# A recommender network on one core: the second group's visual input and projection are taken earlier, the user rows are transposed without padding, and part of the early softmax goes to GpSimd

**Profile.** One profiled execution on the slowest core, in us unless ns is written; L12 is line 12 of the kernel. 1 busy time (PEld: TensorE's weight loads), 2 busy tenths in 40 slices (PEclk: granted clock), 3 DMA queues, 4 the chain that ended last, 5 costly groups with the idle time before them and its releaser, 6 DMA issues.

```text
span 92.6 us, 1469 instructions
## 1 busy us (share of the span) xinstructions
PE 85.0 (92%) x490; PEld 70.4 (76%) x491; DVE 67.7 (73%) x185; ACT 49.4 (53%) x156; POOL 39.1 (42%) x44
## 2 busy tenths in 40 slices
PE   4989958999999999999999999999999999999900
PEld 1347636887998988898889888988898889888800
DVE  1449647999988998396739773977399985298971
ACT  5235497538589654674367436843684252940110
POOL 6475008778778777877778000000019520100000
PEclk9999999999999999999999999999999999999997
DMA  0999799999999999310100000000000000000000
GB/s 4 317 300 223 207 341 330 401 283 260 170 173 158 71 32 44 13 8 1 1 1 1 0 0 0 7 0 0 0 0 0 0 0 0 0 7 0 0 4 7
DMA packets 5289, 7.79 MB, mean 84 GB/s; under 512 B 1621, under 2 KB 2081, under 8 KB 5282
## 3 DMA queue, kind: packets, MB, share of 16 engines
q1 hardware_dynamic: 4258, 7.16, 22.7%
q0 software_dynamic: 1024, 0.54, 16.9%
HBM read 7.68 MB, written 0.02 MB: 83 GB/s over the span
## 4 chain that ended last, share of the span: by engine, by line
PE 68%; DVE 11%; DMA 7%; ACT 4%; SPq 4%; issue 3%; ACTq 0%; DVEq 0%
PE ps_l L772 12%; PE ps_l L775 12%; PE ps_l L774 12%; DMA w_raw<-w 7%; PE ps_xa L710 5%; PE ps_h L733 4%; DVE dot_sink L548 4%; PE ps_h L726 3%; PE ps_h L737 3%; PE ps_h L734 3%; PE ps_h L727 3%; DVE h_lo L530 2%; PE ps_fm L759 2%; PE ps_xa L718 2%; DVE dot_sink L688 2%
## 5 line engine op out<-in xcount | busy, mean ns | idle before, releaser
L548 DVE SCALAR_TENSOR_TENSOR dot_sink<-ps_l,out_b 128x512 f32<-128x512 f32 x24 | 15.6, 687 | 10.1 <-PE ps_l L775 10.1
L772 PE MATMUL ps_l<-w_hi,h_hi 128*128 128x512 f32 x56 | 22.2, 396 | 0.0
L775 PE MATMUL ps_l<-w_hi,h_lo 128*128 128x512 f32 x56 | 22.1, 395 | 0.0
L774 PE MATMUL ps_l<-w_lo,h_hi 128*128 128x512 f32 x56 | 22.1, 395 | 0.0
L285 POOL DMA_INDIRECT user_rows<-user_emb,emb_idx x16 | 17.1, 1069 | 11.0 <-DMA w_raw<-w 5.4
L300 POOL DMA_INDIRECT fm_rows<-fm_user,fm_idx x16 | 15.9, 992 | 4.9 <-issue 4.6
L775 PEld LDWEIGHTS ps_l<-w_hi,h_lo 128*128 128x128 f32 x56 | 10.5, 188 | 2.6
L774 PEld LDWEIGHTS ps_l<-w_lo,h_hi 128*128 128x128 f32 x56 | 10.5, 188 | 2.0
L772 PEld LDWEIGHTS ps_l<-w_hi,h_hi 128*128 128x128 f32 x56 | 10.5, 188 | 2.0
L530 DVE SCALAR_TENSOR_TENSOR h_lo<-ps_h,h_hi 128x512 fp32r<-128x512 f32 x16 | 10.4, 681 | 1.2 <-ACT h_hi L379 1.2
L347 ACT ACTIVATE xa_hi<-ps_xa 64x256 fp32r<-64x256 f32 x7 | 2.7, 381 | 15.6 <-PE ps_xa L710 15.5
(11 more groups left out here) (121 smaller groups left out, 172.2 us busy)
## 6 DMA issues: line engine op xcount, KB each, us to landing
vis_in<-visual SPq DMA_DIRECT2D x8, 256.0 KB, 9.3
lookup_in<-lookup_inputs SPq DMA_DIRECT2D x8, 256.0 KB, 9.6
w_raw<-w SPq DMA_DIRECT2D x4, 256.0 KB, 7.2
out_b<-out_rows SPq DMA_DIRECT2D x1, 768.0 KB, 8.6
fold_w_sb<-fold_w SPq DMA_DIRECT2D x1, 512.0 KB, 3.4
user_rows<-user_emb,emb_idx POOLq DMA_INDIRECT x16, 9.8
w_raw<-hidden_w SPq DMA_DIRECT2D x1, 256.0 KB, 5.4
fm_rows<-fm_user,fm_idx POOLq DMA_INDIRECT x16
```

Of the source, the lines that this page charges most:

```text
L548: last = nc.vector.scalar_tensor_tensor(out=dot_sink[:, tile % 4, j, :], in0=rows, scalar=0.0, in1=w3_b[:, j, :], op0=ALU.max, op1=ALU.mul ...
L772: nc.tensor.matmul(o, hi, r(w2_hi[:, k, :]), start=(k == 0 and tile < ADDED_TILES), stop=False, skip_group_check=True)
L774: nc.tensor.matmul(o, hi, r(w2_lo[:, k, :]), start=False, stop=False, skip_group_check=True)
L775: last = nc.tensor.matmul(o, r(h_lo[:, parity, k, tc]), r(w2_hi[:, k, :]), start=False, stop=(k == KT - 1), skip_group_check=True)
```

**Timings so far.**

| what | value |
|---|---|
| median of three runs | 94.8 us (94.36 to 95.14) |
| profiled execution: time, span | 94.4 us, 92.6 us |
| TensorE busy, 20 to 26 us and 31 to 75 us | 6.00 of 6.00, 44.00 of 44.00 us |
| VectorE busy, 20 to 26 us | 5.80 of 6.00 us |
| granted TensorE clock, mean, to 84 us | 1.00 |
| one projection (six matmuls) in the chain | 0.71 us |
| second projection starts, first layer-2 tile's last passes start | 18.94, 17.86 us |
| rounding of a w2 chunk; its remainder | 0.63; 0.69 us |
| rounding of projected half, of user half of `xa` | 0.47, 0.38 us |
| remainder of projected half, of user half | 0.48, 0.43 us |
| last dots (two halves) start on VectorE | 87.51, 88.71 us |

**Task.**

```python
user = user_emb[user_id]; hr = hour_emb[hour]              # 64 wide each
face = scale[:, None, :] * jnp.tanh(stack([gender, attr, age embeddings]))
embeddings = concatenate([user, hr, face])                  # 5 x 64
fm = linear_part + 0.5 * (square(embeddings.sum(1)) - square(embeddings).sum(1)).sum(1)
vis = visual @ visu_w.T + visu_b                            # 256 -> 64
x = relu(concatenate([embeddings.reshape(B, 320), vis]) @ w1.T + b1)
x = relu(x @ w2.T + b2)
return softmax(fm + x @ w3.T + b3, axis=1)                  # two classes
```

**Patch.** The visual input of group 1 is loaded ahead of w2. Its rounding and its remainder stand ahead of the w2 work, and its projection takes the place of five warming matmuls, ahead of the first transposes, in the bank `ps_fm`. Inputs and hidden roundings of group 0 are interleaved anew with the four w2 chunks. User rows are transposed straight from the gathered rows (64 columns), into partitions 0 to 63 of the bank that holds the projection, so that one full-width instruction on ScalarE and one on VectorE replace two half-width ones; the padding copies go. Of the early softmax, GpSimd takes the sum of logits, the subtraction, the denominators and the products; VectorE keeps maximum and reciprocal. `layer1` and the prologue wait for one `xa` semaphore step per group instead of two, and weight rows and bias are swapped on the host to match.

```diff
         def scales(g):
             return lookup_in[:, g, 1, :].bitcast(fp32)
 
-        def vis_part(g):
-            return ps_xa[0:EMB, 0:GROUP]
-
-        def user_bank(g):
-
-            return ps_fm[:, 0:GROUP] if g == 0 else ps_xa[:, GROUP:2 * GROUP]
-
         def fold_bank(half):
 
             return (ps_fm, ps_l2[2])[half][:, 0:HALF]
+
+        def xa_bank(g):
+
+            return ps_fm if g == 1 else ps_xa
 
         def last_half(half):
 
...
             group_in(0)
             sp.dma_start(w1_raw[:], hidden1_w).then_inc(w1_in, 16)
             sp.dma_start(ident[:], identity).then_inc(ident_in, 16)
+            sp.dma_start(vis_in[:, 1], visual[:, 1]).then_inc(visual_in[1], 16)
             w2_chunk(0)
             w2_chunk(1)
             w2_chunk(2)
             w2_chunk(3)
-            sp.dma_start(vis_in[:, 1], visual[:, 1]).then_inc(visual_in[1], 16)
             sp.dma_start(lookup_in[:, 1], lookup_inputs[:, 1]).then_inc(lookups_in[1], 16)
             sp.dma_start(tab[:, 0:2 * EMB + 2], lookup_tables).then_inc(tab_in, 16)
             sp.dma_start(scale_c[:], scale_cols).then_inc(scale_c_in, 16)
...
                     ).then_inc(user_in[t // TILES_PER_GROUP], 16)
 
             nc.gpsimd.memset(fold_bias[:], 0.0).then_inc(bias_zeroed, 1)
-            nc.gpsimd.memset(visw_hi[:, :, EMB:P], 0.0)
-            nc.gpsimd.memset(visw_lo[:, :, EMB:P], 0.0).then_inc(visw_zeroed, 1)
-            nc.gpsimd.memset(user_pad[:], 0.0).then_inc(pad_zeroed, 1)
+            nc.gpsimd.memset(visw_hi[:, :, 0:EMB], 0.0)
+            nc.gpsimd.memset(visw_lo[:, :, 0:EMB], 0.0).then_inc(visw_zeroed, 1)
             pool.wait_ge(emb_idx_ready, 1)
             gather_users(0, 4)
             pool.wait_ge(w2_in[KT - 1], 16)
...
                 nc.gpsimd.tensor_tensor(out=fm_total[:, tiles(g), :], in0=fm_sum[:, tiles(g), :],
                                         in1=user_rows[:, tiles(g), :], op=ALU.add).then_inc(totals_ready, 1)
 
+            both = lambda x: x.rearrange("p (t a) -> p t a", a=1).to_broadcast([P, ALONE, 2])
+            pool.wait_ge(dots_done, ALONE)
+            pool.wait_ge(base_done, 1)
+            nc.gpsimd.tensor_tensor(out=logits[:], in0=mlp[:, 0:ALONE, :], in1=base[:, 0:ALONE, :],
+                                    op=ALU.add).then_inc(early_logits, 1)
+            pool.wait_ge(early_top, 1)
+            nc.gpsimd.tensor_tensor(out=shifted[:], in0=logits[:], in1=both(top[:]),
+                                    op=ALU.subtract).then_inc(logits_shifted, 1)
+            pool.wait_ge(exp_done, 1)
+            nc.gpsimd.tensor_tensor(out=denom[:, 0:ALONE], in0=expd[:, 0:ALONE, 0], in1=expd[:, 0:ALONE, 1],
+                                    op=ALU.add).then_inc(early_sums, 1)
+            pool.wait_ge(early_inv, 1)
+            nc.gpsimd.tensor_tensor(out=probs[:, 0:ALONE, :], in0=expd[:, 0:ALONE, :], in1=both(inv[:, 0:ALONE]),
+                                    op=ALU.mult).then_inc(probs_done, 1)
+
         @block.scalar
         def _(act):
             def round_scale(g, parity):
...
                 nc.scalar.activation(scale_signed[:, parity, :].bitcast(fp32r), scales(g), ACT.Copy,
                                      scale=sign_of).then_inc(scale_rounded, 1)
 
-            def pad_copy(g, parity):
-                act.wait_ge(user_in[g], 16 * TILES_PER_GROUP)
-                nc.scalar.activation(user_pad[:, parity, :, EMB:P], user_rows[:, tiles(g), :],
-                                     ACT.Copy).then_inc(pad_ready, 1)
-
             def visual_hi(g, parity):
                 act.wait_ge(visual_in[g], 16)
                 nc.scalar.activation(r(vis_hi[:, parity, :, :]), vis_in[:, g], ACT.Copy).then_inc(vis_hi_done, 1)
 
-            def vis_inputs_hi(g, parity):
-                act.wait_ge(projected, g + 1)
-                nc.scalar.activation(r(xa_hi[0:EMB, parity, :]), vis_part(g), ACT.Identity,
-                                     bias=visb[0:EMB, 0:1]).then_inc(xa_hi_done, 1)
-
-            def user_inputs_hi(g, parity):
-                if g == 0:
-                    act.wait_ge(transposed, 1)
-                else:
-                    act.wait_ge(projected, g + 1)
-                nc.scalar.activation(r(xa_hi[EMB:P, parity, :]), user_bank(g)[EMB:P, :],
-                                     ACT.Copy).then_inc(xa_hi_done, 1)
+            def inputs_hi(g, parity):
+                act.wait_ge(xa_ready, g + 1)
+                nc.scalar.activation(r(xa_hi[:, parity, :]), xa_bank(g)[:, 0:GROUP], ACT.Identity,
+                                     bias=visb).then_inc(xa_hi_done, 1)
 
             def fm_scale(g, parity):
 
...
             nc.scalar.activation(fold_t[EMB:P, 0, :], fold_t[EMB:P, 0, :], ACT.Tanh)
             nc.scalar.activation(fold_t[:, 1, :], fold_t[:, 1, :], ACT.Tanh).then_inc(tables_tanh, 1)
             act.wait_ge(visw_in_done, 16)
-            nc.scalar.activation(r(visw_hi[:, :, 0:EMB]), visw, ACT.Copy).then_inc(visw_hi_done, 1)
+            nc.scalar.activation(r(visw_hi[:, :, EMB:P]), visw, ACT.Copy).then_inc(visw_hi_done, 1)
             visual_hi(0, 0)
             round_scale(0, 0)
             fold_half_hi(0)
             fold_half_hi(1)
-            vis_inputs_hi(0, 0)
             act.wait_ge(w1_in, 16)
             nc.scalar.activation(r(w1_hi[:]), w1_raw[:], ACT.Copy).then_inc(w1_hi_done, 1)
+            visual_hi(1, 1)
+            inputs_hi(0, 0)
             w2_split(0)
-            act.wait_ge(pad_zeroed, 1)
-            pad_copy(0, 0)
+            hidden_hi(0, 0, 0)
             w2_split(1)
-            user_inputs_hi(0, 0)
+            hidden_hi(0, 0, 1)
             w2_split(2)
-            hidden_hi(0, 0, 0)
-            hidden_hi(0, 0, 1)
             w2_split(3)
 
-            visual_hi(1, 1)
-            pad_copy(1, 1)
             round_scale(1, 1)
-            user_inputs_hi(1, 1)
-            vis_inputs_hi(1, 1)
+            inputs_hi(1, 1)
             act.wait_ge(tab_in, 16)
             nc.scalar.activation(tab[:, EMB:2 * EMB], tab[:, EMB:2 * EMB], ACT.Tanh).then_inc(act_step, 1)
             act.wait_ge(act_step, 1)
...
                 nc.vector.tensor_tensor(r(vis_lo[:, parity, :, :]), vis_in[:, g], vis_hi[:, parity, :, :],
                                         ALU.subtract).then_inc(vis_lo_done, 1)
 
-            def vis_inputs_lo(g, parity, rounded):
-                dve.wait_ge(xa_hi_done, rounded)
-                nc.vector.scalar_tensor_tensor(out=r(xa_lo[0:EMB, parity, :]), in0=vis_part(g),
-                                               scalar=visb[0:EMB, 0:1], in1=xa_hi[0:EMB, parity, :],
-                                               op0=ALU.add, op1=ALU.subtract).then_inc(xa_lo_done, 1)
-
-            def user_inputs_lo(g, parity, rounded):
-                dve.wait_ge(xa_hi_done, rounded)
-                nc.vector.tensor_tensor(r(xa_lo[EMB:P, parity, :]), user_bank(g)[EMB:P, :],
-                                        xa_hi[EMB:P, parity, :], ALU.subtract).then_inc(xa_lo_done, 1)
+            def inputs_lo(g, parity):
+                dve.wait_ge(xa_hi_done, g + 1)
+                nc.vector.scalar_tensor_tensor(out=r(xa_lo[:, parity, :]), in0=xa_bank(g)[:, 0:GROUP], scalar=visb,
+                                               in1=xa_hi[:, parity, :], op0=ALU.add,
+                                               op1=ALU.subtract).then_inc(xa_lo_done, 1)
 
             def hidden_lo(g, parity, j):
                 dve.wait_ge(h_hi_done, g * 2 + j + 1)
...
                                       in_=fold_bias[:, half * HALF:(half + 1) * HALF]).then_inc(fold_seeded, 1)
 
             dve.wait_ge(visw_hi_done, 1)
-            nc.vector.tensor_tensor(r(visw_lo[:, :, 0:EMB]), visw, visw_hi[:, :, 0:EMB],
+            nc.vector.tensor_tensor(r(visw_lo[:, :, EMB:P]), visw, visw_hi[:, :, EMB:P],
                                     ALU.subtract).then_inc(visw_lo_done, 1)
             visual_lo(0, 0)
             merge_scale(0, 0)
             scaled_hot(0, 0)
             fold_half_lo(0)
             fold_half_lo(1)
-            vis_inputs_lo(0, 0, 1)
             dve.wait_ge(w1_hi_done, 1)
             nc.vector.tensor_tensor(r(w1_lo[:]), w1_raw[:], w1_hi[:], ALU.subtract).then_inc(w1_lo_done, 1)
             plain_hot(0, 0)
+            visual_lo(1, 1)
+            inputs_lo(0, 0)
             w2_rest(0)
-            user_inputs_lo(0, 0, 2)
+            hidden_lo(0, 0, 0)
             w2_rest(1)
-            hidden_lo(0, 0, 0)
             hidden_lo(0, 0, 1)
             w2_rest(2)
             w2_rest(3)
 
-            visual_lo(1, 1)
             make_hots(1, 1)
             dve.wait_ge(out_rows_in, 16)
             output_dots(0)
-            user_inputs_lo(1, 1, 3)
-            vis_inputs_lo(1, 1, 4)
+            inputs_lo(1, 1)
             dve.wait_ge(tab_hi_done, 1)
             nc.vector.tensor_tensor(r(tab_lo[:]), tab[:], tab_hi[:], ALU.subtract).then_inc(tab_lo_done, 1)
             visual_lo(2, 0)
...
```

(88 more changed lines are left out.)

**Effect.** Faster: a run takes 1.1% less time than it did.

The changed kernel takes 93.53 us (median of four, 93.42 to 94.33) beside 94.97 us for the kernel before in the same comparison; the ratio is 0.9894, 95% interval 0.9848 to 0.9939, that is 1.0 us less (0.6 to 1.4). The two medians alone are 1.4 us apart; the text goes by the ratio and its interval. Now and then an execution of any of these kernels takes 1.5% or more longer than the fastest ones, and the ratios leave such executions out. The profiled execution took 93.42 us with a span of 91.3 us, where before it was 94.4 and 92.6.

A forecast was written before the change was run, and what follows sets the result against it. TensorE, busy throughout 31 to 75 us, was taken as the bound, so only the start and the VectorE tail count. Start +0.8, transposes -0.1, tail -0.4 sum to +0.3 us on 94.8; predicted 95.0 us, range 94.0 to 95.9.

The forecast's parts named there:

- The gain of the tail: Softmax tail on VectorE: without the early softmax the last half of the dots starts near 88.3 instead of 88.71, 0.4 us gained.
- The start: Up to the first lookups: visual input lands at 11.60, products start near 14.3, lookups start about 0.8 us late.
- The VectorE queue up to the lookups: Before the lookups: w2 remainders finish near 19.4 instead of 17.7, so the table remainder, which lookups wait for, ends near 23.3.
- The strongest way to the other side: Whole kernel: visual data land earlier, w2 work hides under TensorE, start costs nothing, tail gain and projection's 0.7 count: 93.7 us.
- the whole 0.7 us of the projection: At the start: the projection, gone from behind the first layer-2 tile, returns 0.7 us.
- Little from narrower transposes: Over the loop: narrower transposes may return 0.1 us.
- A dropped clock as the smaller risk: Before the projection: with five filler matmuls gone TensorE idles nearly 2 us, which may lower the granted clock from 1.00.

**Why the prediction was wrong.**

It forecast 95.0 us, by a sum of 0.3 us slower on 94.8, in a range of 94.0 to 95.9; measured were 93.53 us, a ratio of 0.9894 (0.9848 to 0.9939). The main cause of the gain is the tail, where part of the early softmax went to GpSimd and the probabilities of tile 14 went behind the last shift: it is worth 0.8 of the 1.0 us. With the new tail alone on the kernel before, the ratio was 0.9922 (0.9884 to 0.9961), 0.74 us, and with the tail alone undone in the changed kernel only 0.47 us of gain were left.

- **The gain of the tail, put at 0.4 us: the mechanism was right, the size was half.** Taking the early softmax off VectorE does let the dots of tile 14 start when TensorE delivers. From the first lookup to the issue of the output it is 68.22 us in the kernel before, 68.08 with the unpadded transposes alone and 68.13 with the old tail in the changed kernel; with the new tail it is 67.40, 67.29, 67.29, 67.24 and 67.23 in five traces. Each pair that differs by the tail gives 0.8 us. Two terms were too long. The dots of tile 14 were to start near 85.2; with the new tail alone they started at 85.02. And from there to the last half of the dots of tile 15, 2.81 us before, the prediction had 3.1 us, as it added a maximum and a reciprocal. It stayed at 2.81 us.

  The maximum runs while VectorE waits for the end of its own dots: the next operation started 0.12 us after the last accumulator read began with the maximum between them (85.85 to 85.97), and 0.12 us after it without (87.12 to 87.24 in the trace before). The reciprocal stands where the probabilities of tile 14 had taken 0.33 us; the prediction passed over their move. With them still there the last half would start some 0.2 us later, an estimate from these rows, which no run tested alone. As it is, VectorE waits 0.18 us for TensorE at the last half, where the prediction had it late.

  The Trainium skill, "VectorE: DVE Perf Modes", section "Two Vector instructions with no wait between them", models an instruction as held until all earlier ones have finished where the start quadrants of tiles (groups of 32 partitions) change or differ, and otherwise lets it start earlier. Here every tile starts at partition 0, and the trace agrees: the maximum starts at 85.85 while the dots in front of it (from 85.24, 0.69 us long) end at 85.93.

- **The start, put at 0.8 us lost: this step failed, and it turned the sign.** The prediction took 11.60, the landing of the first w2 chunk in the trace before, as the time of that place in the queue, and counted every pass from there. With the visual input in that place, its rounding began at 10.80, and at 10.93 in a second trace. Nor is 11.60 a property of the old order: in four further traces with the old order the first w2 chunk was in by 10.61, 10.76, 11.40 and 11.64. What followed up to the products was nearly as forecast: the remainder delays the projection, the projection delays the transposes, and the products start 2.87 us after the data (13.67 less 10.80), where the prediction had 2.7 (14.3 less 11.6). So the first-layer products are only 0.13 us late in the trace after. Behind them the waits were shorter than forecast: the first layer-2 tile was to end 1.1 us late, and its last passes started 0.40 us late (18.26 against 17.86), and the projection that no longer stands behind it had cost 0.71 us. The lookups started 0.36 us early (22.21 against 22.57). Had the data landed at 11.60, the same stretches of 2.87 and 8.54 us would have put them at 23.01, 0.44 us late; that is an estimate from this trace, and about half of the loss that was forecast.

- **The VectorE queue up to the lookups, put at 23.3 us: over-sized by 0.4 us.** From the landing it was to be 11.7 us; it was 11.3 (22.10 less 10.80). Nor had the wait for it been worth much: in the trace before, the first weight load of the lookups waited 0.34 us for the table remainder, but the matmuls stood 0.30 us apart there instead of the usual 0.23; in the trace after it is 0.23 us. In timed runs the two orders are equal: the changed kernel 0.9884 (0.9835 to 0.9933), the same kernel with the old start 0.9882 (0.9849 to 0.9915). The intervals would still hide a difference of some 0.5 us either way, but 0.8 us lost is out of the question.

- **The strongest way to the other side came true in its time (93.7 us), in part by luck.** It counted a free start, a tail gain of 0.4 us and the whole 0.7 us of the projection. The visual data did land earlier, in a landing that moves by more than that from trace to trace. The w2 work hid only in part, with 0.27 us more of waiting in the first layer-2 tile (0.40 less 0.13), so that the projection's 0.71 us left 0.44 us: from the first products to the lookups it is 8.54 and 8.55 us, against 8.98 us in three traces of the old order. In timed runs not even that shows, since the same kernel with the old start is as fast. What made up the time was a tail gain twice as large.

- **Little from narrower transposes, put at 0.1 us over the loop: right.** A weight load of 64 columns took 110 ns against 139 for 128, the matmul 272 ns in both, and a group 9.34 us against 9.36; over the whole stretch from the lookups to the output 0.1 us is seen (68.22 against 68.08 and 68.13). Unpadded transposes and full-width rounding alone gave 0.9989 (0.9945 to 1.0034). The Trainium skill, "TensorE: Matmul & The Clock Gate", section "LDWEIGHTS (loading the stationary operand)", has the load's time in proportion to the columns; an estimate by its formula is 107 ns for 128 and 53 ns for 64, and the measured pair is further apart from it at 64 columns, so the measurement stands.

- **A dropped clock as the smaller risk: not seen in the changed kernel's traces** (granted clock 1.00 at the start in both). TensorE was to idle nearly 2 us before the projection; it idled 0.29 and 0.59 us there. A dropped clock is seen in one execution of a kernel with the same start (see the last section). Two later executions of the changed kernel had a mean granted clock of 0.975 and 0.982, but one of the kernel before had 0.972, so it is no mark of the new start alone.

What stays open is the start's own share. With the tail undone 0.47 us of gain are left (0.2 to 0.7), of which the unpadded transposes alone show 0.1 us (its interval reaches 0.5). The new order is timed in two pairs: with the old tail it gives 0.36 us (0.9951 against 0.9989), with the new tail nothing (0.9884 against 0.9882). In the traces the lookups start at 22.21 and 22.35 with it and at 22.17, 22.59 and 22.98 without, 0.3 us earlier on average, but the landings alone scatter by more. Whether the order gives 0.3 us or nothing, these runs don't settle. For the tail a third timed pair agrees: on unpadded transposes and the old start it takes the ratio from 0.9989 to 0.9882, 1.0 us, give or take 0.5.

**What to carry to other kernels.**

A long block of small linked operations on the engine that drains the last tiles costs its full length only until that engine catches up with the producer; read from the trace where it next waits. Price an operation that stays by what it adds between two neighbours that remain: here a maximum of 0.17 us added next to nothing, because it ran in a wait that was there anyway. And look in the diff for what else leaves the same stretch. A time read off one trace for a DMA landing is a draw, not a position in a queue: here it moved by 1.0 us between executions, more than the whole change of order was to bring. Where a change acts after such a landing, compare kernels by an interval that begins behind it, and time the parts apart.

**What was not expected of the hardware.**

The landing of the first 256 KB behind the first-layer weights moved from 10.61 to 11.64 between traces of the same order of loads, and the gathered user rows, which go by another queue at the same time, let the transposes start at 12.15 in one trace and at 12.96 in another. The Trainium skill, "DMA: Bandwidth & Descriptors", section "Queues, rings and completion order", says that a copy is split over rings on up to 16 DMA engines and that completion is not first in, first out for the issuing engine; a spread of this kind fits, though these runs don't show which engine was last.

The execution that took 96.42 us, of the changed kernel with the old tail, had a late landing and then a lower clock. Its scales landed so late that ScalarE waited 2.46 us for them, until 9.86. Busy time by stretch, the clock being the third figure from the end:

```profile
9.00:12.00 3.00, 0.76 (x5) 0.26 (x4) 1.56 (x5) 2.03 (x5) 0.00 (x0) 1.00 1.09 326
...
13.00:14.00 1.00, 1.00 (x7) 1.00 (x6) 0.53 (x1) 0.00 (x0) 0.00 (x0) 0.50 0.38 57
14.00:15.00 1.00, 1.00 (x5) 0.63 (x5) 0.00 (x0) 0.16 (x1) 0.00 (x0) 0.50 0.93 262
15.00:16.00 1.00, 1.00 (x4) 0.57 (x3) 0.62 (x2) 0.83 (x2) 0.00 (x0) 0.50 1.05 395
16.00:18.00 2.00, 1.90 (x13) 1.43 (x12) 1.08 (x2) 1.15 (x3) 0.86 (x1) 0.91 1.02 400
```

TensorE worked for 0.76 of 3.00 us from 9 to 12, and from 13 to 16 the granted clock was 0.50, which is the lower level of 1.2 GHz; it was back during 16 to 18. Whether the idling brought the clock down, one trace doesn't show. Its first lookup came at 24.42, some 2.1 us later than in the changed kernel's own traces, and from there on it lost nothing: 68.13 us to the issue of the output, beside 68.08 and 68.22 with the same tail.
